# Layer 1 of a four-layer transformer kernel: value products ahead of the residual additions on GpSimd, the first value sum ahead of the transposed maxima on VectorE, two roots in one instruction

## The chip, the cores and the metric

The kernel runs on one core of one Trainium2 chip. The metric is the device time of one execution in microseconds (us); lower is better. TensorE (PE), VectorE (DVE), ScalarE (ACT) and GpSimd (POOL) each run their own list of instructions strictly in order; SyncE (SP) and ScalarE issue DMAs. Engines wait for each other by semaphores alone.

## What is computed

Four layers act on x of 32 batches x 256 tokens x 128 features. Each layer adds an attention branch and a feed-forward branch of the same layer norm:

```
x = L0_attn_x
xn = _layernorm(x, axis=-1)
x = x + _L0_attn_ref(xn, ...) + _L0_ffn_ref(xn, ...)
xn = _layernorm(x, axis=-1)
x = x + _L1_attn_ref(xn, ...) + _L1_ffn_ref(xn, ...)
...
```

The change lies in the first layer ("Layer 1" of its title, l == 0 in the code and called L0 here). Its feed-forward branch is itself a small block: a root-mean-square norm of xn (eps 1e-6), then, for each token by itself, an attention among that token's 16 heads of 8 features (scores of 16 x 16, softmax, sum of values), an output projection, an addition of xn, a second root-mean-square norm, and a softmax-weighted sum of 8 experts. The token's own attention has no sum over tokens, so TensorE cannot do it: GpSimd multiplies and VectorE sums.

## The kernel before, in words

**Staging.** A batch is 256 tokens: two blocks (b = 0, 1) of 128 tokens on the partitions. Each layer goes through 32 steps n, with several batches in flight: a word of an engine's list acts on batch n + k, with k fixed for each word. `VECTOR_ORDER`, `SCALAR_ORDER`, `GPSIMD_ORDER` and `ORDER` (TensorE) are these lists, written by hand; `places_in_step` and `words` merge the lists of two layers where one ends and the next begins. Nothing reorders work at run time.

**The words that matter**, in L0:
- `M0` to `M7`: TensorE makes score tiles of 128x1024 in PSUM, VectorE takes their maxima (L1092). `T0`: the maxima are transposed on TensorE (L567), ScalarE writes their high part (L855), VectorE the rest (L1099). `E0` to `E7` score again with the maxima subtracted, ScalarE takes exponentials (L835), `V` multiplies by values, `oz` (L844) copies the sums out.
- `A0` to `A3`: transposed xn, q and k, v, and the token block's q, k, v. `rest` (L1013), `high` (L809) and `middle` (L816) on VectorE and ScalarE split q and k into bfloat16 parts, `lowest` on GpSimd (L1344) makes the third. `A3` on VectorE (L1035) writes `tok`.
- The token attention: `products0` and `products1` on GpSimd (L1357; one word for each block, four instructions of 128x512 each) multiply q and k of batch n+2. VectorE sums them (`scores0`, `scores1`, L1104), takes the maximum (L1112) and subtracts it (`in0`, `in1`, L1113). ScalarE exponentiates (`tokens0`, `tokens1`, L890). `values0` and `values1` on GpSimd (L1369; four instructions of 128x512 each, batch n+1) multiply by the values, into the same buffers as the products (`B.prod[0]`, named g in the rows, and `B.prod[1]`). `mix0` and `mix1` on VectorE (L1133) sum that. `sums` (L1121, L1122) and `divide` (L1129) normalise. `products0` of the next batch may overwrite its buffer only after `mix0`.
- `F0` to `F5`: projection, second norm (`x1` on GpSimd, L1376 to L1384), gate and experts; `Y` sums all of it into `pY` on TensorE.
- `rstd` on GpSimd (L1303 to L1317) makes the layer norm's 1/sqrt and the first root-mean-square norm's factor r1 of batch n+3, `norm` (L1325, two instructions) writes xn, `base` (L1333, L1335) adds biases to x and xn for batch n+1.
- `Y`'s transfers and those of `stack` and `place` are on SyncE's queue, the loads of x on ScalarE's; neither GpSimd nor VectorE issues any.

**What ties the engines.** The three PSUM tiles of `ring` are handed out in the order of `ORDER[0]`: a tile is written again only when the tile three places earlier was read by VectorE or ScalarE. So `M1` on TensorE needs `A3` read, `F3` needs `M1` read, `F0` needs `T0` read by VectorE, `F4` needs `M3` read.

**Beginnings.** At the first word of a layer (four steps before its first batch is due) TensorE and GpSimd wait for `L.prepared`, which VectorE signals once it has scaled the layer's weights (L957 to L968).

The list of each engine that the change touches stands as follows, in L0:

```
SCALAR   A0 F0 high load on E0 middle F2 E1 router E2 E3 scale F4 E4 E5 F5 tokens0 E6 tokens1 E7 oz A2 T0
VECTOR   O0 M0 F1 rest A3 M1 mix0 M2 F3 sums mix1 gate M3 divide stats M4 finish scores0 in0 M5 scores1 in1 M6 M7 T0
GPSIMD   base values0 values1 x1 lowest products0 products1 rstd norm
```

Of the kernel before, what the change touches and what calls it, by code (L numbers as in the profile page):

```python
# [32 lines left out]
ALU = mybir.AluOpType  # L33
# [4 lines left out]
P = 128  # L38
BLK = S // P
# [16 lines left out]
DMA = 16  # L56
# [3 lines left out]
def columns(fields):  # L60
# [48 lines left out]
    "stack place store",  # L109
]  # L110
SCALAR_ORDER = [
# [4 lines left out]
]  # L116
VECTOR_ORDER = [
# [4 lines left out]
]  # L122
GPSIMD_ORDER = [
    "base values0 values1 x1 lowest products0 products1 rstd norm",
    "base rstd norm lowest",
    "base rstd norm lowest",
    "base rstd norm lowest choose",
# [51 lines left out]
def by_word(l, begin, actions):  # L179

    def run(n, word):
        if word == "begin":
            begin()
            return
        ahead, action = actions[word]
        if works(n, ahead):
            m = n + ahead
            action(m, m % 2, (NB * l + m) % 3)
    return run


def passed(engine, L, m, signal):

    K, i = (L, m) if m >= 0 else (L.before, m + NB)
    if K is not None:
        sem, count = signal(K, i)
        engine.wait_ge(sem, count)
# [19 lines left out]
def build(nc, x_in_dram, weights_dram, ints_dram, const_dram, constb_dram, out_dram, layers=LAYERS):  # L217
    with ExitStack() as ctx:
        def sb(name, shape, dt=F32):
            return ctx.enter_context(nc.sbuf_tensor(name, shape, dt))  # L220
# [17 lines left out]
        B = Names()  # L238
# [3 lines left out]
        B.x = sb("x", [P, 3, S])  # L242
        B.stats = sb("stats", [P, BLK, 6])
        B.mv = sb("mv", [P, BLK, 2])
        B.ve = sb("ve", [P, BLK])
        B.rstd = sb("rstd", [P, BLK])
        B.xn = sb("xn", [P, 2, S])
        B.xb = sb("xb", [P, 3, S])
        B.xnT = sb("xnT", [P, 3, S])
# [48 lines left out]
        c = lambda name: const[:, CONST[name][0]:CONST[name][1]]  # L298
# [4 lines left out]
        consts_loaded = sem("consts_loaded")  # L303
# [9 lines left out]
        for l in range(layers):  # L313
            q = f"L{l}_"
            TE = 6 if CAUSAL[l] else 8
            L = Names()
# [626 lines left out]
def vector_program(nc, block, B, layer_state, full, read, c, w_loaded, consts_loaded, constb, constb_ready):  # L943
    @block.vector
    def _(dve):
# [3 lines left out]
        def layer(L):  # L949
            l, w = L.l, L.w  # L950
# [180 lines left out]
            def token_mix(n, p, b):  # L1131
                dve.wait_ge(L.value_ready, PIECES * (2 * n + b) + PIECES)
                dve.tensor_reduce(B.mix[:, p, b * D:(b + 1) * D], B.prod[b].rearrange("p (a g) -> p a g", g=H),  # L1133
                                  AX.X, ALU.add).then_inc(L.value_read, 1)
# [106 lines left out]
            def last_sum(m, p, s):  # L1241
# [8 lines left out]
            actions = {  # L1250
                "stats": (3, ln_stats), "A1": (2, rotate), "rest": (2, remainder), "A2": (2, values_in),
                "A3": (2, token_qkv), "T0": (1, max_low), "O0": (-1, lambda m, p, s: normalise(m)),
                "finish": (-1, last_sum)}
            for k in range(L.TE):
                actions[f"M{k}"] = (1, lambda m, p, s, k=k: maxima(m, k))
            if l == 0:
                actions.update({
                    "scores0": (2, lambda m, p, s: token_scores(m, p, 0)), "scores1": (2, lambda m, p, s: token_scores(m, p, 1)),
                    "in0": (2, lambda m, p, s: token_softmax_in(m, p, 0)), "in1": (2, lambda m, p, s: token_softmax_in(m, p, 1)),
                    "sums": (1, lambda m, p, s: token_sums(m, p)), "divide": (1, lambda m, p, s: token_divide(m, p)),  # L1260
                    "mix0": (1, lambda m, p, s: token_mix(m, p, 0)), "mix1": (1, lambda m, p, s: token_mix(m, p, 1)),
                    "F1": (0, x1), "F3": (0, lambda m, p, s: gate_in(m)), "gate": (0, lambda m, p, s: gate_out(m))})
            if l in (1, 2):
                for k in range(8):
# [14 lines left out]
def gpsimd_program(nc, block, B, layer_state, read, c, consts_loaded, cleared, w_loaded):  # L1279
    @block.gpsimd  # L1280
    def _(pool):
# [13 lines left out]
        def layer(L):  # L1295
            l, w = L.l, L.w
            power = c("neghalf")[:, 0:BLK]

            def rstd(m, q, s):
                pool.wait_ge(consts_loaded, 2 * DMA)  # L1300
                pool.wait_ge(L.ln_stats, 2 * m + 2)
                passed(pool, L, m - 1, lambda K, i: (K.rstd_ready, i + 1))
                pool.tensor_scalar(B.ve[:, :], B.mv[:, :, 1], 1e-5, None, ALU.add).then_inc(L.ln_var, 1)  # L1303
                pool.wait_ge(L.ln_var, m + 1)
                passed(pool, L, m - 1, lambda K, i: (K.xn_ready, i + 1))
                pool.tensor_tensor(B.rstd[:, :], B.ve[:, :], power, ALU.pow).then_inc(L.rstd_ready, 1)
                if l == 0:
                    need(pool, L.r_ready, m)
                    pool.wait_ge(L.rstd_ready, m + 1)
                    pool.tensor_tensor(B.sv[:, 1, :], B.rstd[:, :], B.rstd[:, :], ALU.mult).then_inc(L.sv_ready, 1)  # L1310
                    pool.wait_ge(L.sv_ready, 3 * m + 1)
                    pool.tensor_tensor(B.sv[:, 1, :], B.sv[:, 1, :], B.mv[:, :, 1], ALU.mult).then_inc(L.sv_ready, 1)
                    pool.wait_ge(consts_loaded, 2 * DMA)
                    pool.wait_ge(L.sv_ready, 3 * m + 2)
                    pool.tensor_scalar(B.sv[:, 1, :], B.sv[:, 1, :], 1e-6, None, ALU.add).then_inc(L.sv_ready, 1)
                    pool.wait_ge(L.sv_ready, 3 * m + 3)
                    pool.tensor_tensor(B.r1[:, q, :], B.sv[:, 1, :], power, ALU.pow).then_inc(L.r_ready, 1)  # L1317

            def norm(m, p, s):

                pool.wait_ge(consts_loaded, 2 * DMA)
                pool.wait_ge(L.rstd_ready, m + 1)
                passed(pool, L, m - 2, lambda K, i: (K.xb_ready, i + 1))
                for b in range(BLK):
                    t = pool.tensor_scalar(B.xn[:, p, b * D:(b + 1) * D], B.x[:, s, b * D:(b + 1) * D],  # L1325
                                           B.mv[:, b, 0:1], B.rstd[:, b:b + 1], ALU.subtract, ALU.mult)
                t.then_inc(L.xn_ready, 1)

            def base(m, p, s):

                pool.wait_ge(L.xn_ready, m + 1)
                passed(pool, L, m - 3, lambda K, i: (K.residual_done, i + 1))
                t = pool.tensor_tensor(B.xb[:, s, :], B.x[:, s, :], w("bo"), ALU.add)  # L1333
                if l == 0:
                    t = pool.tensor_tensor(B.x1b[:, p, :], B.xn[:, p, :], w("bo2"), ALU.add)  # L1335
                if l == 3:
                    t.then_inc(L.pool_sum, 1)
                    pool.wait_ge(L.pool_sum, m + 1)
                    t = pool.tensor_tensor(B.xb[:, s, :], B.xb[:, s, :], B.xn[:, p, :], ALU.add)
                t.then_inc(L.xb_ready, 1)  # L1340
# [45 lines left out]
            def choose(m, q, s):  # L1386
# [10 lines left out]
                "products0": (2, lambda m, p, s: score_products(m, p, 0)), "products1": (2, lambda m, p, s: score_products(m, p, 1)),  # L1397
                "x1": (0, second_norm),
                "values0": (1, lambda m, p, s: value_products(m, p, 0)), "values1": (1, lambda m, p, s: value_products(m, p, 1)), "choose": (1, choose)}
            return by_word(l, lambda: pool.wait_ge(L.prepared, 2 if l == 0 else 1), actions)  # L1400

        along(GPSIMD_ORDER, [layer(L) for L in layer_state])

# [166 lines left out]
```

## Time and profile before

| | |
|---|---|
| median of 3 runs | 3767.43 us (3763.75 to 3767.9) |
| profiled execution: its time, its span | 3770.01 us, 3768.2 us |
| PE busy | 3341.3 us (89%) |
| DVE busy | 2728.5 us (72%) |
| ACT busy | 1938.7 us (51%) |
| POOL busy | 1391.9 us (37%) |
| mean granted TensorE clock | 0.987 |

The shares are means over four unlike layers. L0 runs over roughly the first 1040 us; there POOL is busy 9 tenths of every slice, and in the rest 1 or 2 tenths. In the rows a start is in us from the start of the span, then the duration, the engine, the line, out<-in, and in brackets the idle time of the engine before the instruction and what ended it. "x4" merges four instructions. An instruction of VectorE that has to wait for something other than a semaphore shows that wait in its own duration.

### The profile page before, as it was taken

How to read it: one execution, taken by the hardware profiler on the slowest of the kernel's cores; microseconds unless marked ns; L12 is line 12 of the kernel's file. 1: busy time of each engine (PE TensorE's matmuls, PEld its weight loads, DVE VectorE, ACT ScalarE, POOL GpSimd, SP SyncE). 2: the span in 40 equal slices, each digit the busy share in tenths (PEclk: the TensorE clock that was granted, in tenths of full speed). 3: DMA queues.
4: the chain of work that ended last, by engine and by line, in shares of the span. 5: the costliest groups of instructions: out<-in, count | busy, mean ns of one | idle time of the engine just before them, and what ended most of it. 6: DMA issues, size and time to landing. Idle time of an engine off the chain costs nothing. (4 is left out here: it accounts for less than half of the span.)

```text
span 3768.2 us, 77067 instructions
## 1 busy us (share of the span) xinstructions
PE 3341.3 (89%) x28932; PEld 2429.0 (64%) x28932; DVE 2728.5 (72%) x5481; ACT 1938.7 (51%) x3233; POOL 1391.9 (37%) x1677
## 2 busy tenths in 40 slices
PE   2888888888889999998898999999999889999998
PEld 1455555555567777776676666676666667777776
DVE  5888888888856666666677677667667756777775
ACT  0555555555555555555444444444444445666665
POOL 8999999998712122121110110011011012222221
PEclk7999999999999999999999999999999999999999
DMA  2111111111123322222111111111111112222221
GB/s 74 48 51 51 51 50 48 48 48 48 42 59 92 90 66 70 69 65 63 34 49 45 44 45 40 32 36 44 32 35 42 34 30 67 72 72 76 72 73 48
DMA packets 369986, 203.00 MB, mean 54 GB/s; under 512 B 26960, under 2 KB 367056, under 8 KB 369488
## 3 DMA queue, kind: packets, MB, share of 16 engines
q1 hardware_dynamic: 347088, 181.29, 17.5%
q10 hardware_dynamic: 22528, 16.79, 1.5%
q8 instruction: 231, 3.78, 0.4%
q14 instruction: 139, 1.14, 0.1%
HBM read 28.10 MB, written 16.78 MB: 12 GB/s over the span
## 5 line engine op out<-in xcount | busy, mean ns | idle before, releaser
L1092 DVE TENSOR_REDUCE nm<-ring 128x4 f32<-128x1024 f32 (+1 forms) x896 | 1086.4, 1218 | 270.6 <-PE ring L511 253.8
L835 ACT ACTIVATE prob<-ring 128x1024 f32<-128x1024 f32 x896 | 913.0, 1029 | 581.5 <-PE ring L511 575.9
L511 PE MATMUL ring<-QS,KS 128*128 128x256 bf16 (+1 forms) x4096 | 590.9, 260 | 102.2 <-DVE acc L1146 46.9
L511 PE MATMUL ring<-KS,QS 126*128 126x256 bf16 x4096 | 595.7, 260 | 62.8 <-DVE nm L1092 31.6
L511 PE MATMUL ring<-xnT,w_even 128*128 128x256 f32 x2176 | 519.1, 385 | 32.5 <-DVE nm L1092 19.2
L511 PEld LDWEIGHTS ring<-QS,KS 128*128 128x128 bf16 x4096 | 353.0, 98 | 255.2 <-DVE acc L1146 64.3
L511 PE MATMUL pOZ<-prob,V 128*32 128x256 f32 (+1 forms) x8192 | 489.7, 359 | 19.9 <-ACT prob L835 19.9
L511 PE MATMUL ring<-constb_sb 128*128 128x256 bf16 x2048 | 479.3, 275 | 27.3 <-DVE nm L1092 13.4
L511 PEld LDWEIGHTS ring<-KS,QS 126*128 126x128 bf16 x4096 | 361.2, 98 | 198.4 <-DVE nm L1092 42.1
L511 PEld LDWEIGHTS ring<-xnT,w_even 128*128 128x128 f32 x2176 | 397.6, 191 | 106.2 <-DVE nm L1092 28.1
L1344 POOL TENSOR_TENSOR parts<-res,parts 128x512 bf16<-128x512 f32 x128 | 148.4, 1159 | 639.7 <-ACT parts L816 639.7
L886 ACT ACTIVATE sg<-ring 128x512 f32<-128x512 f32 x320 | 176.8, 552 | 329.2 <-PE ring L511 328.8
L1333 POOL TENSOR_TENSOR xb<-x,w_even 128x256 f32<-128x256 f32 x64 | 46.6, 728 | 788.2 <-DVE xo L1232 751.6
L1194 DVE TENSOR_TENSOR g<-ring,sg 128x512 f32<-128x512 f32 (+1 forms) x256 | 168.0, 656 | 230.9 <-ACT sg L886 230.8
L511 PEld LDWEIGHTS pOZ<-prob,V 128*32 128x32 f32 x8192 | 208.5, 109 | 187.5 <-issue 73.6
L1303 POOL TENSOR_SCALAR ve<-mv 128x2 f32<-128x2 f32 x128 | 29.5, 230 | 724.9 <-issue 720.8
L511 PEld LDWEIGHTS ring<-constb_sb 128*128 128x128 bf16 x2048 | 178.3, 97 | 149.2 <-DVE nm L1092 54.9
L511 PE MATMUL ring<-w_even,sg 128*128 128x512 f32 (+2 forms) x512 | 172.3, 456 | 49.9 <-DVE nm L1092 38.7
L511 PE MATMUL ring<-xnT,w_odd 128*128 128x256 f32 (+1 forms) x832 | 209.1, 383 | 1.1 <-ACT xnT L798 1.1
L1325 POOL TENSOR_SCALAR xn<-x,mv,rstd 128x128 f32<-128x128 f32 x256 | 202.7, 800 | 15.9 <-issue 15.9
L511 PE MATMUL ring<-w_even,g 128*128 128x128 f32 (+1 forms) x2048 | 203.5, 285 | 0.0
L511 PEld LDWEIGHTS ring<-w_even,g 128*128 128x128 f32 (+1 forms) x2048 | 183.5, 191 | 29.4 <-issue 13.6
(175 smaller groups left out, 5207.8 us busy)
## 6 DMA issues: line engine op xcount, KB each, us to landing
QS<-parts SPq DMA_DIRECT2D x1152, 64.0 KB
KS<-parts SPq DMA_DIRECT2D x1152, 64.0 KB
xres<-xo SPq DMA_DIRECT2D x96, 128.0 KB, 1.9
x<-xres ACTq DMA_DIRECT2D x96, 128.0 KB, 2.0
x<-x_dram ACTq DMA_DIRECT2D x32, 128.0 KB, 2.1
QS<-nmT SPq DMA_DIRECT2D x256, 8.0 KB, 1.8
out_dram<-xo SPq DMA_DIRECT2D x32, 128.0 KB, 2.0
w_even<-w_dram SPq DMA_DIRECT2D x4, 505.0 KB, 3.7
```

The costliest lines, as they stand in the source:

```text
L511: return pe.matmul(out, lhsT, rhs, start=start, stop=stop, skip_group_check=loose)
L835: act.activation(B.prob[:, k % PROBS, :], tile[:, :], ACT.Exp, scale=SCALE).then_inc(done, 1)
L886: act.activation(B.sg[:, k % 2, 0:width], tile[:, 0:width], ACT.Silu).then_inc(L.gated, 1)
L1092: dve.tensor_reduce(B.nm[:, b, h0:h0 + heads], tile[:, :].rearrange("p (h k) -> p h k", k=keys), AX.X, ALU.max, negate=True).then_inc(done, 1)
L1194: dve.tensor_tensor(g, tile[:, BANK:BANK + width], B.sg[:, k % 2, 0:width], ALU.mult).then_inc(done, 1)
L1303: pool.tensor_scalar(B.ve[:, :], B.mv[:, :, 1], 1e-5, None, ALU.add).then_inc(L.ln_var, 1)
L1325: t = pool.tensor_scalar(B.xn[:, p, b * D:(b + 1) * D], B.x[:, s, b * D:(b + 1) * D], B.mv[:, b, 0:1], B.rstd[:, b:b + 1], ALU.subtract, A ...
L1333: t = pool.tensor_tensor(B.xb[:, s, :], B.x[:, s, :], w("bo"), ALU.add)
L1344: pool.tensor_tensor(B.parts[:, q, :, 2, :], B.res[:, :, :], B.parts[:, q, :, 1, :], ALU.subtract)\
```

## The change

`tokens0` goes ahead of `F5` on ScalarE. `mix0` on VectorE leaves its place behind `M1` and goes to the end of the step before, behind `M7` and ahead of `T0` (so it acts on batch n+2 there). `values0` goes ahead of `base` on GpSimd. `rstd` in L0 makes both variances, ve and (1 + 1e-6) ve + 1e-11, takes both roots in one instruction of 128x4, and gets r1 by two multiplications: five instructions for six. GpSimd's wait for `L.prepared` moves from the layer's first word to the first batch's `base`, in all layers.

```
 SCALAR_ORDER = [
-    "A0 F0 high load on E0 middle F2 E1 router E2 E3 scale F4 E4 E5 F5 tokens0 E6 tokens1 E7 oz A2 T0",
+    "A0 F0 high load on E0 middle F2 E1 router E2 E3 scale F4 E4 E5 tokens0 F5 E6 tokens1 E7 oz A2 T0",
...
 VECTOR_ORDER = [
-    "O0 M0 F1 rest A3 M1 mix0 M2 F3 sums mix1 gate M3 divide stats M4 finish scores0 in0 M5 scores1 in1 M6 M7 T0",
+    "O0 M0 F1 rest A3 M1 M2 F3 sums mix1 gate M3 divide stats M4 finish scores0 in0 M5 scores1 in1 M6 M7 mix0 T0",
...
 GPSIMD_ORDER = [
-    "base values0 values1 x1 lowest products0 products1 rstd norm",
+    "values0 base values1 x1 lowest products0 products1 rstd norm",
...
-        B.ve = sb("ve", [P, BLK])
-        B.rstd = sb("rstd", [P, BLK])
+        B.ve = sb("ve", [P, 2, BLK])
+        B.rstd = sb("rstd", [P, 2, BLK])
...
-                    "mix0": (1, lambda m, p, s: token_mix(m, p, 0)), "mix1": (1, lambda m, p, s: token_mix(m, p, 1)),
+                    "mix0": (2, lambda m, p, s: token_mix(m, p, 0)), "mix1": (1, lambda m, p, s: token_mix(m, p, 1)),
...
-                pool.tensor_scalar(B.ve[:, :], B.mv[:, :, 1], 1e-5, None, ALU.add).then_inc(L.ln_var, 1)
-                pool.wait_ge(L.ln_var, m + 1)
+                kinds = 2 if l == 0 else 1
+                pool.tensor_scalar(B.ve[:, 0, :], B.mv[:, :, 1], 1e-5, None, ALU.add).then_inc(L.ln_var, 1)
+                if l == 0:
+                    pool.tensor_scalar(B.ve[:, 1, :], B.mv[:, :, 1], 1.0 + 1e-6, 1e-11, ALU.mult, ALU.add).then_inc(L.ln_var, 1)
+                pool.wait_ge(L.ln_var, kinds * (m + 1))
                 passed(pool, L, m - 1, lambda K, i: (K.xn_ready, i + 1))
-                pool.tensor_tensor(B.rstd[:, :], B.ve[:, :], power, ALU.pow).then_inc(L.rstd_ready, 1)
+                pool.tensor_tensor(B.rstd[:, 0:kinds, :], B.ve[:, 0:kinds, :],
+                                   c("neghalf")[:, 0:kinds * BLK].rearrange("p (a b) -> p a b", b=BLK), ALU.pow)\
+                    .then_inc(L.rstd_ready, 1)
                 if l == 0:
                     need(pool, L.r_ready, m)
                     pool.wait_ge(L.rstd_ready, m + 1)
-                    pool.tensor_tensor(B.sv[:, 1, :], B.rstd[:, :], B.rstd[:, :], ALU.mult).then_inc(L.sv_ready, 1)
-                    pool.wait_ge(L.sv_ready, 3 * m + 1)
-                    pool.tensor_tensor(B.sv[:, 1, :], B.sv[:, 1, :], B.mv[:, :, 1], ALU.mult).then_inc(L.sv_ready, 1)
-                    pool.wait_ge(consts_loaded, 2 * DMA)
-                    pool.wait_ge(L.sv_ready, 3 * m + 2)
-                    pool.tensor_scalar(B.sv[:, 1, :], B.sv[:, 1, :], 1e-6, None, ALU.add).then_inc(L.sv_ready, 1)
-                    pool.wait_ge(L.sv_ready, 3 * m + 3)
-                    pool.tensor_tensor(B.r1[:, q, :], B.sv[:, 1, :], power, ALU.pow).then_inc(L.r_ready, 1)
+                    pool.tensor_tensor(B.sv[:, 1, :], B.ve[:, 0, :], B.rstd[:, 0, :], ALU.mult).then_inc(L.sv_ready, 1)
+                    pool.wait_ge(L.sv_ready, m + 1)
+                    pool.tensor_tensor(B.r1[:, q, :], B.sv[:, 1, :], B.rstd[:, 1, :], ALU.mult).then_inc(L.r_ready, 1)
...
             def base(m, p, s):
 
                 pool.wait_ge(L.xn_ready, m + 1)
+                if m == 0:
+                    pool.wait_ge(L.prepared, 2 if l == 0 else 1)
...
-            return by_word(l, lambda: pool.wait_ge(L.prepared, 2 if l == 0 else 1), actions)
+            return by_word(l, lambda: None, actions)
```

## Rows read from the trace of the kernel before

**Rows 1.** Busy time by engine in a stretch of steady L0: columns PE, PEld, DVE, ACT, POOL
```profile
300.00:600.00 300.00, 260.43 (x2031) 165.58 (x2032) 263.70 (x397) 174.97 (x411) 279.17 (x316) 1.00 0.18 50
```

**Rows 2.** Timeline of POOL over one step, 600 to 632 us
```profile
602.83 0.64 POOL L1335 TENSOR_TENSOR shared<-xn,w_even 128x256 f32<-128x256 f32 x1
603.54 5.01 POOL L1369 TENSOR_TENSOR g<-qk,tok 128x512 f32<-128x512 f32 x4
...
615.63 1.16 POOL L1344 TENSOR_TENSOR parts<-res,parts 128x512 bf16<-128x512 f32 x1
618.02 4.94 POOL L1357 TENSOR_TENSOR g<-tok 128x512 f32<-128x512 f32 x4 [1.23 <-DVE mix L1133]
622.92 5.14 POOL L1357 TENSOR_TENSOR prod<-tok 128x512 f32<-128x512 f32 x4
628.02 0.24 POOL L1303 TENSOR_SCALAR ve<-mv 128x2 f32<-128x2 f32 x1
...
630.98 1.58 POOL L1325 TENSOR_SCALAR xn<-x,mv,rstd 128x128 f32<-128x128 f32 x2
```

**Rows 3.** Timeline of DVE over the same step
```profile
600.42 2.28 DVE L1104 TENSOR_REDUCE qk<-prod 128x256 f32<-128x2048 f32 x1
...
603.18 0.57 DVE L1113 TENSOR_TENSOR qk<-qk,am 128x256 f32<-128x256 f32 x1
603.68 2.34 DVE L1092 TENSOR_REDUCE nm<-ring 128x4 f32<-128x1024 f32 x2
608.26 0.41 DVE L1099 TENSOR_TENSOR nmT<-ring,nmT 16x256 bf16<-16x256 f32 x1 [2.24 <-ACT nmT L855]
...
614.46 1.23 DVE L1092 TENSOR_REDUCE nm<-ring 128x4 f32<-128x1024 f32 x1 [0.71 <-PE ring L511]
615.60 2.28 DVE L1133 TENSOR_REDUCE mix<-g 128x128 f32<-128x2048 f32 x1
617.79 1.22 DVE L1092 TENSOR_REDUCE nm<-ring 128x4 f32<-128x1024 f32 x1
...
622.90 1.22 DVE L1092 TENSOR_REDUCE nm<-ring 128x4 f32<-128x1024 f32 x1
624.04 0.42 DVE L1129 TENSOR_TENSOR mix<-mix,am 128x256 f32<-128x256 f32 x1
...
629.33 0.42 DVE L1113 TENSOR_TENSOR shared<-shared,am 128x256 f32<-128x256 f32 x1
...
630.81 2.28 DVE L1104 TENSOR_REDUCE shared<-prod 128x256 f32<-128x2048 f32 x1
```

**Rows 4.** Timeline of PE over the same step
```profile
615.83 0.58 PE L511 MATMUL ring<-w_even,sg 128*128 128x8 f32 x4 [0.66 <-DVE nm L1092]
616.27 0.60 PE L511 MATMUL ring<-KS,QS 126*128 126x256 bf16 x4
...
622.25 0.61 PE L511 MATMUL ring<-KS,QS 126*128 126x256 bf16 x4
```

**Rows 5.** Timeline of ACT over the same step
```profile
602.99 0.47 ACT L890 ACTIVATE qk<-qk 128x256 f32<-128x256 f32 x1
...
614.39 0.62 ACT L816 ACTIVATE parts<-res 128x512 bf16<-128x512 f32 x1
...
628.22 1.99 ACT L835 ACTIVATE prob<-ring 128x1024 f32<-128x1024 f32 x2
```

**Rows 6.** Timeline of DVE in the first steps, 0 to 125 us
```profile
47.85 1.12 DVE L1113 TENSOR_TENSOR qk<-qk,am 128x256 f32<-128x256 f32 x1
...
69.62 7.18 DVE L1129 TENSOR_TENSOR mix<-mix,am 128x256 f32<-128x256 f32 x1
```

**Rows 7.** Timeline of POOL in the same stretch
```profile
45.00 5.08 POOL L1357 TENSOR_TENSOR prod<-tok 128x512 f32<-128x512 f32 x4
...
71.64 4.88 POOL L1357 TENSOR_TENSOR prod<-tok 128x512 f32<-128x512 f32 x4
```

**Rows 8.** Groups of POOL instructions, 0 to 1100 us
```profile
L1306 POOL TENSOR_TENSOR rstd<-ve,const_sb 128x2 f32<-128x2 f32 x36 | 25.5, 709 | 3.0
...
L1310 POOL TENSOR_TENSOR sv<-rstd 128x2 f32<-128x2 f32 x32 | 6.3, 198 | 4.5
```

**Rows 9.** Who waited for whom, POOL, the whole span
```profile
POOL xb L1333 <- DVE w_odd L964: 7.2, 1, 7.2
```

More of the change, by code:

```diff
@@ L1325, in norm @@
                     t = pool.tensor_scalar(B.xn[:, p, b * D:(b + 1) * D], B.x[:, s, b * D:(b + 1) * D],
-                                           B.mv[:, b, 0:1], B.rstd[:, b:b + 1], ALU.subtract, ALU.mult)
+                                           B.mv[:, b, 0:1], B.rstd[:, 0, b:b + 1], ALU.subtract, ALU.mult)
                 t.then_inc(L.xn_ready, 1)
```

## The prediction, made before the changed kernel was run

> **What bounds the kernel now.** First the busy time by stretch: only L0, the first 1040 of 3768 us, is touched in earnest, and there three engines are nearly full: POOL 279 of 300 us, DVE 264, PE 260 [rows 1]. Such shares do not say which one sets the pace, so next come the timelines of one step. A step is 30.39 us long: scores1 on DVE starts at 600.42 and again at 630.81 [rows 3]. All 28 or so full steps of L0 look like it, so 0.1 us per step is 2.8 us of the total.
>
> POOL waits 1.23 us in each step, for mix0, before products0 [rows 2]. So POOL is not the bound. DVE waits 2.24 us ahead of T0, for ACT, and 0.71 us ahead of M1, for PE [rows 3]. What the reader is to see is the piece between M1 and M3. PE can write F3 only when DVE has read M1, and waits 0.66 us for that; then it writes M2 and goes on without a gap until M3, which begins at 622.25 and is ready at 622.86 [rows 4]. DVE starts M3 at 622.90 [rows 3]. So M1 to M3 takes PE as long as it takes DVE, and mix0, which DVE does in that stretch, is done beside PE's work. From M3 to M7 DVE has no idle time at all; it finishes M7 at 606.02 (next step: 636.41), and then comes the gap ahead of T0.
>
> **mix0 moves.** It leaves a stretch where PE would not be faster without it: M2 can't start before PE has it, 616.27 + 0.60 = 616.87, against 617.79 now, and M3 stays at 622.90. Gain there: none; DVE idles instead, ahead of M2 and M3. It enters the gap ahead of T0. Start to start it takes 617.79 - 615.60 = 2.19 us [rows 3], and the gap is 2.24. Two instructions on end overlap by 0.08 us, so mix0 runs from 636.33 to T0's new start at 638.52; T0 starts now at 608.26 + 30.39 = 638.65. That is 0.13 us sooner. From T0 to M3 (608.26 to 622.90, 14.64 us) every link hangs on T0: F0 on PE needs its tile, A1 and A3 follow, then rest, tok, M1. So the step becomes 13.43 (M3 to mix0) + 2.19 + 14.64 = 30.26 us, all of it DVE's list and the PE links in between. mix0 itself waits for nothing, if values0 is done by 636.33 (below).
>
> **tokens0 moves.** ACT has finished E4 and E5 at 628.22 + 1.99 = 630.21 [rows 5] and in0 is done at 629.75 [rows 3]. tokens0 (0.47 us) then runs in the time in which ACT waits for PE's F5, and no longer between F5 and E6. The chain F5, E6, E7, oz, T0 on ACT gets some 0.35 us shorter, but T0 now waits for DVE, so this is worth nothing by itself. What it does is free values0: it may start at about 630.7 and not at 603.54 + 30.39 = 633.93 [rows 2].
>
> **POOL's list.** products0 has no mix0 to wait for (it was read half a step before); lowest must wait for middle on ACT, which ends at 614.39 + 0.62 = 615.01 [rows 5]. So lowest runs 615.03 to 616.15, products0 from 616.15, products1 from 621.05 (4.9 us each, 1.225 us apiece for the four instructions), where they begin now at 618.02 and 622.92 [rows 2]. In rstd an addition and a root go and a two-step addition comes. The 128x2 root takes 709 ns and a 128x2 product 198 [rows 8], so a 128x4 root costs between 0.71 us (width is free) and 0.71 + 0.51 = 1.22 us (all beyond a product is by column); no row has another width, and I take 1.22, since 128x2 products are nearly all fixed cost and the root's excess is then its arithmetic. rstd, now 630.98 - 628.02 = 2.96 us [rows 2], takes about 2.35 (1.85 at the other end). Either way POOL is done with norm at 630.2 or sooner and waits for tokens0. values0 ends near 635.9, 0.4 us or more ahead of mix0; base (1.4 us), values1 and x1 follow and end near 614.4 of the next step, ahead of middle. POOL has slack everywhere, so the shorter rstd is hidden behind the wait for tokens0 and gives nothing but in the first step (0.6 us). The additions for xb and x1b come 5 us later in the list and are still done before F1 on DVE needs them.
>
> **What the moves collide with.** Here is the term that decides. divide (L1129) and in0, in1 (L1113) read two operands from SBUF. Undisturbed they take 0.42 us. At 47.85 one takes 1.12 us: POOL's four products run from 45.00, one each 1.22 us, and the next ends at 48.6 [rows 6, 7]. At 603.18 in1 takes 0.57: POOL's addition ends at 603.47 [rows 2, 3]. At 69.62 one takes 7.18 us, until POOL's last product at 76.52 [rows 6, 7]. So such an instruction waits for the end of the POOL instruction that is running (and once for a whole chain of them). The Trainium skill, "SBUF — State Buffer", section "Who interferes with whom", says that a VectorE instruction with two SBUF inputs contends with a GpSimd instruction that reads SBUF, and that the pair of ports is locked for a whole instruction; it says too that a reduction, as mix0 is, never contends on this chip. By that rule, the trace agrees (7.18 and 1.12 us against 0.42).
>
> Now each step has 0.15 us of it in all: divide comes at 624.04, just as POOL's first piece ends (624.15), in0 falls among the tiny instructions of rstd. After the change POOL is 1.87 us ahead at products1. Its pieces end at 622.3, 623.5, 624.7; divide comes at 624.04 and waits to 624.6: 0.56 us. in0 then comes at 629.9; the second half of norm ends at 630.15 at my price of the root: 0.15 us (none at the low one). values0 starts 0.55 us after in0 ends, in1 comes 3.8 us after in0 ends, that is 3.26 us into values0, whose third piece ends at 3.6: 0.33 us. For each, the ends are 0 (now: divide) and one piece, 1.2 us. All three lie between M3 and mix0, where DVE has no gap left to swallow them: the 2.24 us ahead of T0 that hid such things is taken by mix0. Step: 30.26 - 0.15 + 0.56 + 0.15 + 0.33 = 31.15 us, 0.76 more than now; over 28 steps +21 us.
>
> **The ends.** The 7.18 us at 69.62 delay all that follows on DVE, and the first T0 with it. In the new order DVE stands before M0 until values0 of batch 0 is done (some 3.5 us later than now), wins most of that back at M2, and reaches divide at about 69.4, again amid POOL's products. With a wait of one piece T0 comes some 4 us sooner than now; with the long wait again, at the same time. Of about eight such meetings in different positions one was long, so I take 4 us off. GpSimd's wait for the weights of the second layer, 7.2 us at 936 us [rows 9], goes, but mix0 there had slack; it pushed products0 by 3.3 us and one in0 by 1 us: -1 us. In layers 2 to 4 POOL would have stood waiting for the residual anyway: 0.
>
> **Sum.** +21 - 4 - 1 = +16 us, on the profiled execution's own 3770.0 us; that lies 2.6 us above the median of the runs, so against the median: 3767.4 + 16 = 3784.
>
> **Rivals.**
> - The meetings stay as cheap as now (0 to 0.15 us a step), because POOL's pieces end where DVE arrives. For it: the present schedule shows exactly that at divide. Against: three positions would have to fall well at once, and POOL's start is pinned to middle. Step 30.11 to 30.26, so -8 to -4 us, and with the ends -13 to -9: 3755 to 3759. This is the side opposite to my forecast. Chance 0.22.
> - Half way, 0.3 to 0.6 us in all: step 30.4 to 30.7, 0 to +9, with the ends -5 to +4: about 3767. Chance 0.2.
> - The long wait recurs. If divide in every step stays shut out until products1 is through (626.0), it loses 1.9 us and not 0.56: +1.3 a step, +37 more, 3821; if it strikes only some steps, 3795 to 3810. For: 7.18 us once, among back-to-back products, as here. Against: 47.85, the same kind of meeting, waited for one piece. Chance 0.1.
> - The change does not do what it says: values0 late, so that DVE stands before mix0 with T0 behind it, and behind that place, E0 and F0. From 0.4 us of delay on it counts one for one; 0.4 us more than that would be +11 us, about 3779 without the collisions. Against: tokens0 is done at 630.7 to 631.0 and needs nothing that is late. Chance 0.03.
>
> My forecast, 0.7 to 1.5 us of meetings a step (3774 to 3797), keeps 0.45.
>
> **How the numbers follow.** A measurement here tells 0.2% (7.5 us) from no change. Faster by more: the first rival, 0.22. Within: the second and the edge of mine, 0.22. Slower: the rest, 0.56. The range goes from 3757, in the first rival, to 3808, in the third.
>
> **What would show it.** Right: no idle time of DVE ahead of T0; idle time ahead of M2 and M3, for PE; POOL products0 waiting for ACT's middle by way of lowest, never for mix0; L1129 with a median near 1 us and L1113 in the second half of the step near 0.75; steps of 31.2 us. Wrong: L1129 and L1113 at 0.42 and steps of 30.2 or less; M3 on DVE ahead of 7.2 us after M1, which would mean that PE had room there; or L1133 of mix0 waiting for L1369.

## The result, and the profile after

| | before | after |
|---|---|---|
| median of the runs taken side by side (5 each) | 3765.34 us (3761.9 to 3767.9) | 3785.87 us (3783.72 to 3786.37) |
| ratio, 95% interval | | 1.0053 (1.0039 to 1.0068) |
| profiled execution: its time, its span | 3770.01 us, 3768.2 us | 3784.33 us, 3782.5 us |
| step of L0 | 30.39 us | 30.94 us |

The change makes the kernel 20.5 us (0.53%) slower; forecast were +16 us and 3784. The page after, its busy time by engine, and the stretch that answers to [rows 1] (columns PE, PEld, DVE, ACT, POOL):

```profile
PE 3343.2 (88%) x28932; PEld 2428.4 (64%) x28932; DVE 2746.4 (73%) x5481; ACT 1939.7 (51%) x3233; POOL 1378.5 (36%) x1645
```

```profile
300.00:600.00 300.00, 254.33 (x1961) 160.22 (x1962) 264.70 (x381) 171.33 (x403) 266.82 (x298) 0.99 0.17 47
```

POOL's busy time fell by 12 us in that stretch and that of DVE rose by 1, and yet the step grew. So the shares don't hold the answer; the timeline of DVE over one step does, from M3 (606.18) to the next M3 (637.11):

```profile
602.78 2.23 DVE L1133 TENSOR_REDUCE mix<-prod 128x128 f32<-128x2048 f32 x1
...
606.18 1.23 DVE L1092 TENSOR_REDUCE nm<-ring 128x4 f32<-128x1024 f32 x1 [0.91 <-PE ring L511]
607.33 0.59 DVE L1129 TENSOR_TENSOR mix<-mix,am 128x256 f32<-128x256 f32 x1
...
612.78 0.48 DVE L1113 TENSOR_TENSOR qk<-qk,am 128x256 f32<-128x256 f32 x1
...
617.08 1.02 DVE L1113 TENSOR_TENSOR qk<-qk,am 128x256 f32<-128x256 f32 x1
618.02 2.34 DVE L1092 TENSOR_REDUCE nm<-ring 128x4 f32<-128x1024 f32 x2
620.29 2.27 DVE L1133 TENSOR_REDUCE mix<-g 128x128 f32<-128x2048 f32 x1
622.48 0.40 DVE L1099 TENSOR_TENSOR nmT<-ring,nmT 16x256 bf16<-16x256 f32 x1
...
631.11 1.23 DVE L1092 TENSOR_REDUCE nm<-ring 128x4 f32<-128x1024 f32 x1 [1.22 <-PE ring L511]
...
637.11 1.23 DVE L1092 TENSOR_REDUCE nm<-ring 128x4 f32<-128x1024 f32 x1 [0.91 <-PE ring L511]
653.42 0.40 DVE L1099 TENSOR_TENSOR nmT<-ring,nmT 16x256 bf16<-16x256 f32 x1
```

The 2.24 us of idle time ahead of T0 [rows 3] are gone: mix0 stands there. DVE now idles 1.22 us ahead of M2 and 0.91 us ahead of M3, for PE, and from M3 to T0 it has no gap. T0 to M3 takes 637.11 - 622.48 = 14.63 us, M3 to T0 622.48 - 606.18 = 16.30, against 15.75 before. Three instructions in that piece take longer than their undisturbed 0.42 us: divide 0.59, in0 0.48, in1 1.02, 0.83 us in all. Without them the step would be 30.11; with them it is 30.94. POOL in the same step:

```profile
605.15 5.12 POOL L1359 TENSOR_TENSOR prod<-tok 128x512 f32<-128x512 f32 x4 [0.72 <-DVE mix L1133]
...
610.93 1.02 POOL L1309 TENSOR_TENSOR rstd<-ve,const_sb 128x4 f32<-128x4 f32 x1
...
612.55 1.58 POOL L1325 TENSOR_SCALAR xn<-x,mv,rstd 128x128 f32<-128x128 f32 x2
614.10 5.13 POOL L1371 TENSOR_TENSOR g<-qk,tok 128x512 f32<-128x512 f32 x4
```

products0 no longer waits for mix0, but products1 waits 0.72 us for mix1 (602.78 to 605.01 above). values0 follows norm without a wait, and in1 at 617.08 falls into its third piece.

Not all steps are like this one. Twice in this execution in1 waited much longer, as this row of DVE and that of POOL beside it show for the first of them:

```profile
239.35 3.53 DVE L1113 TENSOR_TENSOR qk<-qk,am 128x256 f32<-128x256 f32 x1
```

```profile
236.36 4.95 POOL L1371 TENSOR_TENSOR g<-qk,tok 128x512 f32<-128x512 f32 x4
...
241.96 0.63 POOL L1337 TENSOR_TENSOR shared<-xn,w_even 128x256 f32<-128x256 f32 x1
```

It ends at 242.88, so it was let in at about 242.5, when POOL had done all of values0 and both instructions of base (the last row, to 242.59). Those two steps take 33.64 us each and the ones behind them 31.31 and 31.70: 6.5 us in all. The first steps, DVE and then POOL:

```profile
70.06 5.73 DVE L1129 TENSOR_TENSOR mix<-mix,am 128x256 f32<-128x256 f32 x1
...
89.63 0.40 DVE L1099 TENSOR_TENSOR nmT<-ring,nmT 16x256 bf16<-16x256 f32 x1
```

```profile
65.74 4.91 POOL L1359 TENSOR_TENSOR g<-tok 128x512 f32<-128x512 f32 x4
70.61 4.90 POOL L1359 TENSOR_TENSOR prod<-tok 128x512 f32<-128x512 f32 x4
```

**The ledger**, by how much later each T0 comes than the same T0 before: first T0 -0.14 us (89.63 against 89.77), second -0.85; then 27 steps by 0.55 us are 14.9 and the two long waits 6.5, which, less some 0.3 us by which one step of before was longer, brings it to +20.3 at 962.78. The last step of L0 gives 2.1 back (30.99 us, before 33.05), so L0 ends at +17.9. In the later layers another 3.6 go, but every other profile of this study, before_rstd with the old orders too, is 2.4 to 5.2 us shorter there than that one profile of before, which lay 4.7 us above its median: no sign of an effect of the change. The medians lie 20.5 us apart, 2.6 more than L0 accounts for; with one profiled execution of each kernel that rest is not placed.

### The profile page after: what moved, and what is told of

Its sections match the earlier page's. It is cut to its first block and busy times, and to the rows that moved or that the text cites. A ratio compares the mean times of both kernels' runs of the same rounds, so it can differ in the third digit from the quotient of the medians.

```text
span 3782.5 us, 77004 instructions
## 1 busy us (share of the span) xinstructions
PE 3343.2 (88%) x28932; PEld 2428.4 (64%) x28932; DVE 2746.4 (73%) x5481; ACT 1939.7 (51%) x3233; POOL 1378.5 (36%) x1645
```

## The experiments

Three sets, each beside runs of the kernel before on the same chip: before was 3766.24 us (24 runs) in the first, 3766.29 (20) in the second, 3767.36 (23) in the third. Each time is the median of 5 to 12 runs, with the lowest and the highest in brackets; each profile is of one of them. A step is the distance of two T0 in steady L0.

### First set: is it DVE's list, and is it the instructions with two inputs?

**mix0_back.** The changed kernel with mix0 where it was before, all else kept.

```diff
- ... A3 M1 M2 F3 ... M6 M7 mix0 T0      "mix0": (2, ...)
+ ... A3 M1 mix0 M2 F3 ... M6 M7 T0      "mix0": (1, ...)
```

> The changed kernel with mix0 alone put back behind M1 on VectorE (batch n+1). Theory (VectorE's two-input instructions wait for GpSimd's between M3 and T0, and only mix0's new place leaves no gap to swallow that): the gap ahead of T0 is back and takes the waits of divide, in0 and in1; the step is then set by ScalarE's chain F5, E6, E7, oz, T0, which is 0.35 us shorter without tokens0, so about 30.05 us; over 28 steps 10 us less than the kernel before, 3750 to 3760 us. Rival (values0 ahead of base, or the other new places on GpSimd, cost the time by themselves): it stays above 3775 us with steps of 30.8 us or more.

Measured: 3755.35 us (3754.1 to 3757.05), ratio 0.9972 (0.9961 to 0.9983), step 30.09. DVE:

```profile
626.98 1.09 DVE L1113 TENSOR_TENSOR shared<-shared,am 128x256 f32<-128x256 f32 x1
628.00 2.34 DVE L1092 TENSOR_REDUCE nm<-ring 128x4 f32<-128x1024 f32 x2
631.75 0.41 DVE L1099 TENSOR_TENSOR nmT<-ring,nmT 16x256 bf16<-16x256 f32 x1 [1.41 <-ACT nmT L855]
```

in1 takes as long as in the changed kernel (1.09 against 1.02), but T0 still has 1.41 us of idle time ahead of it, and the wait disappears in it. So the move of mix0 is what costs, 3785.87 - 3755.35 = 30.5 us (ratios 1.0053 and 0.9972), and the rest of the change is a gain of 11.

**one_input.** The changed kernel with in0, in1 and divide replaced by instructions of the same size that read one input. It leaves out the subtraction of the token maxima and the division by the sums.

```diff
-                dve.tensor_tensor(att, att, ... ALU.subtract)
+                dve.tensor_reduce(B.att[p][:, b, :], B.att[p][:, b, :].unsqueeze(2), AX.X, ALU.max)
...
-                dve.tensor_tensor(mix, mix, am, ALU.mult)
+                dve.tensor_reduce(B.mix[:, p, :], B.mix[:, p, :].unsqueeze(2), AX.X, ALU.max)
```

> The changed kernel, with the subtraction of the maximum in in0 and in1 and the division in divide left out: each becomes a reduction over an axis of one element, of the same 128x256 size, with one input from SBUF. Theory: 0.83 us of waits a step go, and the three waits of 2.7 to 5.3 us in all; steps of 30.0 to 30.15 us instead of 30.94; 28 x 0.83 + 6 + 5 = 34 us less than the changed kernel, about 3752 us, below the kernel before. Rival (the 2.2 us of mix0 itself on VectorE's path are the cost, whatever the inputs of the others): steps stay at 30.7 us or more, above 3775 us.

Measured: 3754.75 us (3752.14 to 3760.92), ratio 0.9971 (0.9959 to 0.9984), step 30.09. All instructions of line 1129, with lowest, median and highest duration in ns:

```profile
L1129 DVE TENSOR_REDUCE mix<-mix x32: 407/409/411, 69.9 to 1015.2; 128x256 f32<-128x256 f32 x32
```

Not one of them waits, at the start either, with POOL's work as it was. With their waits goes the whole loss, and more: 31 us less than the changed kernel, of which 28 x 0.85 = 24 in the step and the rest for the most part in the long waits: 6.5 us of in1, and 3.3 at the start, where the first T0 comes at 86.36 and not 89.63. One step near the end of L0 gives 2.9 of it back (36.52, in the changed kernel 33.59). The start:

```profile
84.15 2.29 DVE L1133 TENSOR_REDUCE mix<-g 128x128 f32<-128x2048 f32 x1 [2.42 <-POOL g L1371]
86.36 0.40 DVE L1099 TENSOR_TENSOR nmT<-ring,nmT 16x256 bf16<-16x256 f32 x1
```

mix0 with its 2.2 us still stands ahead of T0 here, so it is not its length that costs.

**before_one_input.** The same edit in the kernel before; it leaves out the same.

> The kernel before, with the same three instructions replaced by one-input reductions. Theory: its 0.15 us of waits lie ahead of a gap of 2.24 us, so the step stays at 30.38 us; only the 7.18 us at the start go, which brings T0 of the first step 4 to 6 us forward: 3759 to 3763 us. Rival (such instructions cost time wherever they stand): each step is shorter by what it is in the changed kernel, 0.5 us or more, 3750 us or less.

Measured: 3758.54 us (3755.6 to 3763.3), ratio 0.9979 (0.9970 to 0.9988). The first T0 comes at 83.03 and not 89.77, the step stays 30.38. So before the change these waits cost the 6.7 us of the start and nothing in a steady step.

**stats_divide.** An attempt to keep the change and mend it: stats goes into DVE's new idle time ahead of M2, divide into that ahead of M3.

```diff
- ... M1 M2 F3 sums mix1 gate M3 divide stats M4 ...
+ ... M1 stats M2 F3 sums mix1 gate divide M3 M4 ...
```

> The changed kernel, with stats moved ahead of M2 and divide ahead of M3 on VectorE, into the idle time of 1.22 and 0.91 us there. Theory: 0.74 + 0.51 us leave the stretch from M3 to T0, so that VectorE alone would allow 29.7 us; the step is then set by ScalarE's chain into T0 at about 30.05 us, with some 0.3 us of idle time ahead of T0 again; 3752 to 3762 us. Rival (VectorE's list between M3 and T0 is not what sets the step): 3780 us or more.

Measured: 3769.03 us (3765.58 to 3771.28), ratio 1.0007 (0.9998 to 1.0016), step 30.51 and not 30.05, and the time 7 us above the range expected. DVE and then POOL:

```profile
624.45 1.51 DVE L1129 TENSOR_TENSOR mix<-mix,am 128x256 f32<-128x256 f32 x1
625.88 2.34 DVE L1092 TENSOR_REDUCE nm<-ring 128x4 f32<-128x1024 f32 x2
```

```profile
624.41 5.10 POOL L1359 TENSOR_TENSOR prod<-tok 128x512 f32<-128x512 f32 x4 [0.73 <-DVE mix L1133]
```

The end of mix1 releases products1, and on DVE only the two short instructions of gate stand between mix1 and divide. The first piece of products1 begins 0.04 us ahead of divide, which waits the whole piece, 1.09 us, and pushes M3 from some 625.45 to 625.88. Here the expectation missed the wait of divide: right behind the event that starts POOL, an instruction with two inputs meets nearly the whole of a piece.

### Second set: what each word is worth, and the long waits

**before_tokens0.** The kernel before with tokens0 ahead of F5 on ScalarE, one word moved.

```diff
- ... E4 E5 F5 tokens0 E6 ...
+ ... E4 E5 tokens0 F5 E6 ...
```

> The kernel before, with tokens0 alone moved ahead of F5 on ScalarE. Theory: its step is set by ScalarE's chain F5, E6, E7, oz, T0, which gets 0.30 to 0.35 us shorter, so the gain of mix0_back is this one word's: steps of 30.04 to 30.1 us, 28 x 0.3 = 8 us less, 3756 to 3760 us. Rival (the other parts, the order on GpSimd or the root, carry the gain of mix0_back): steps stay at 30.38 us, 3764 us or more.

Measured: 3755.92 us (3755.36 to 3757.77), ratio 0.9975 (0.9964 to 0.9985), step 30.08. DVE:

```profile
598.81 0.57 DVE L1113 TENSOR_TENSOR qk<-qk,am 128x256 f32<-128x256 f32 x1
603.58 0.41 DVE L1099 TENSOR_TENSOR nmT<-ring,nmT 16x256 bf16<-16x256 f32 x1 [1.93 <-ACT nmT L855]
```

T0 waited for ScalarE's chain, and that chain became 0.31 us shorter: as the prediction said of it (0.35). It is "worth nothing by itself" only where T0 stands behind mix0. This one word holds the gain that mix0_back showed.

**tokens0_late.** The changed kernel with tokens0 behind F5 again.

```diff
- ... E4 E5 tokens0 F5 E6 ...
+ ... E4 E5 F5 tokens0 E6 ...
```

> The changed kernel with tokens0 put back behind F5. Theory: values0 then starts 0.4 us after F5's end and not ahead of F5, mix0 waits for it on VectorE and T0 stands behind mix0: F5's end to T0 becomes 0.4 + 5.15 + 0.1 + 2.2 us, steps of about 33 us, 28 x 2 = 55 to 60 us more than the changed kernel, about 3840 us. Rival (values0 has room to spare, tokens0's place does not matter to it): within 5 us of the changed kernel.

Measured: 3877.78 us (3877.19 to 3879.45), ratio 1.0296 (1.0282 to 1.0310), steps of 34.1 us; expected were 33 and about 3840. DVE, then PE, then the stretches (columns PE, PEld, DVE, ACT, POOL, granted clock, DMA):

```profile
602.89 2.29 DVE L1133 TENSOR_REDUCE mix<-g 128x128 f32<-128x2048 f32 x1 [2.56 <-POOL g L1371]
605.10 0.40 DVE L1099 TENSOR_TENSOR nmT<-ring,nmT 16x256 bf16<-16x256 f32 x1
```

```profile
605.64 0.66 PE L641 MATMUL ring<-const_sb,mix 128*128 128x128 f32 x2 [2.73 <-DVE nmT L1099]
606.10 1.06 PE L511 MATMUL ring<-KS,QS 126*128 126x256 bf16 x4
```

```profile
602.00:605.00 3.00, 0.72 (x5) 0.42 (x4) 2.11 (x1) 0.65 (x3) 3.00 (x4) 1.00 0.00 0
605.00:608.00 3.00, 2.36 (x11) 2.10 (x12) 1.99 (x5) 0.38 (x1) 3.00 (x4) 0.54 0.07 20
608.00:612.00 4.00, 3.58 (x17) 2.24 (x16) 3.23 (x9) 1.53 (x3) 3.04 (x6) 0.92 0.24 71
```

The rival "values0 late" is real: without the earlier tokens0, mix0 waits 2.56 us with T0 behind it. M3 to T0 took 18.37 us, as expected (33 - 14.63 = 18.4). The 1.1 us more are in T0 to M3, 15.77 instead of 14.63: PE had been idle for 2.73 us, and then the granted clock was 0.54, near the lower of its two levels, 1.2 GHz, so that the four matmuls of M0 took 1.06 us instead of 0.60; in the next stretch it was 0.92. The Trainium skill, "TensorE: Matmul & The Clock Gate", part 1, says that the throttled clock is the default and that activity releases it; the trace agrees.

**gapped.** The changed kernel, in which each piece of products and values waits for the end of the piece ahead of it.

```diff
+                        need(pool, L.score_ready, PIECES * (2 * m + b) + i // part)
                         pool.tensor_tensor(out, qh, kg, ALU.mult).then_inc(L.score_ready, 1)
...
+                        need(pool, L.value_ready, PIECES * (2 * m + b) + i // part)
                         pool.tensor_tensor(out, ah, vd, ALU.mult).then_inc(L.value_ready, 1)
```

> The changed kernel, with a wait between any two of GpSimd's product instructions (each waits on the semaphore of the one before). Theory of the long waits (VectorE is shut out while GpSimd's next instruction is already there when the last ends): the 5.7 us in the first divide falls to 1.6 us or less, the 3.5 us cases of in1 do not come, every wait is one piece at most; the step stays near 30.9 us (30.7 to 31.3, since the pieces move by up to 0.3 us against in1): 3770 to 3785 us. Rival (the long waits have nothing to do with the pieces following each other at once): the first divide still takes over 4 us.

Measured: 3776.28 us (3774.92 to 3778.56), ratio 1.0028 (1.0017 to 1.0039), step 30.70. No long wait anywhere in the profiled L0 (1.43 us at most), as the expectation had it; whether the added waits are the reason stays open, since base_first below has no long wait either and does not have them. DVE at the start and in a steady step:

```profile
71.17 0.41 DVE L1129 TENSOR_TENSOR mix<-mix,am 128x256 f32<-128x256 f32 x1
...
87.36 2.29 DVE L1133 TENSOR_REDUCE mix<-g 128x128 f32<-128x2048 f32 x1 [3.66 <-POOL g L1373]
89.56 0.40 DVE L1099 TENSOR_TENSOR nmT<-ring,nmT 16x256 bf16<-16x256 f32 x1
...
611.78 2.29 DVE L1133 TENSOR_REDUCE mix<-g 128x128 f32<-128x2048 f32 x1 [0.22 <-POOL g L1373]
```

The first T0 nevertheless comes no sooner (89.56 against 89.63): DVE is early, and mix0 then waits 3.66 us for values0, which the added waits have made later: it ends at 87.33. In one_input, which has neither them nor the long wait, it ends at 84.12, and T0 comes 3.3 us sooner than in the changed kernel. So with mix0 ahead of T0 the end of values0 sets the first T0 once divide is short, and what is won there is 3.3 us.

**mix0_back_gapped.** mix0_back and gapped together.

```diff
- ... M1 M2 F3 ... M7 mix0 T0            "mix0": (2, ...)
+ ... M1 mix0 M2 F3 ... M7 T0            "mix0": (1, ...)
...
+                        need(pool, L.score_ready, ...)
...
+                        need(pool, L.value_ready, ...)
```

> mix0_back with the same waits between GpSimd's product instructions. Theory: the step stays at 30.09 us, for VectorE has 1.4 us to spare ahead of T0 and GpSimd 1.5 us ahead of products0, and the long wait in the first divide (6.9 us) falls to 1.6 us or less, which brings the first T0 4 to 6 us forward: 3748 to 3753 us, the fastest of all. Rival (the waits cost GpSimd its slack): 3756 us or more, steps above 30.2 us.

Measured: 3773.42 us (3772.26 to 3774.61), ratio 1.0018 (1.0009 to 1.0027). The start is as expected (first T0 at 85.11, 4.7 us sooner), the step is not: 30.83 instead of 30.09. DVE and ACT in one step:

```profile
636.87 1.44 DVE L1113 TENSOR_TENSOR shared<-shared,am 128x256 f32<-128x256 f32 x1
```

```profile
638.34 0.42 ACT L890 ACTIVATE shared<-shared 128x256 f32<-128x256 f32 x1 [1.15 <-DVE shared L1113]
```

POOL's pieces have shifted, so that divide waits 0.56 us and in1 1.02, and ScalarE waits 1.15 us for in1 in front of tokens1, with E7 and oz, and so T0, behind it. The cover ahead of T0 does not swallow waits that hold up ScalarE's chain. How much of the 0.74 us that is, gapped_tokens1 below tells: 0.19.

### Third set: which version keeps the gain

**stats_only.** The changed kernel with stats alone moved ahead of M2.

```diff
- ... M1 M2 F3 sums mix1 gate M3 divide stats M4 ...
+ ... M1 stats M2 F3 sums mix1 gate M3 divide M4 ...
```

> The changed kernel with stats alone moved ahead of M2 on VectorE, divide left behind M3. Theory: 0.74 us leave the stretch from M3 to T0 and the waits of divide, in0 and in1 stay 0.17, 0.06 and 0.6 us, so the step is 30.94 - 0.74 = 30.20 us (30.1 to 30.3), 20 us less than the changed kernel and up to 6 more if the two long waits of in1 do not come: 3760 to 3767 us. Rival (the stretch from M3 to T0 is not what sets the step, stats_divide gained by another way): above 3775 us.

Measured: 3756.39 us (3751.92 to 3758.16), ratio 0.9967 (0.9954 to 0.9979), step 30.17. stats reads one input and fits into the 1.22 us in which DVE stands for PE; the piece without gaps, and the step with it, gets 0.77 us shorter. That is 0.74 for stats, 0.19 and 0.06 for shorter waits of in1 and in0, less some 0.2 for which mix0 now waits: it begins at 631.28, when values0 has ended (631.25). in1 takes 0.83 us and at most 1.24, without the long waits of the changed kernel; the first divide took 5.00. The time came out 3.6 us below the range expected: 28 x 0.77 and the 6.5 of the long waits make 28 us off the changed kernel, where 26 were expected at most.

**base_first.** The changed kernel with base ahead of values0, as it was.

```diff
- "values0 base values1 x1 lowest ...",
+ "base values0 values1 x1 lowest ...",
```

> The changed kernel with base ahead of values0 again on GpSimd. Theory: values0 ends 1.37 us later, 0.3 to 0.4 us after VectorE is done with M7, so mix0 waits for it; in1 waits 0.7 us; steps of 31.3 to 31.4 us, 12 us more than the changed kernel, 3792 to 3802 us. Rival (values0 has room to spare): within 3 us of the changed kernel.

Measured: 3790.02 us (3782.64 to 3796.69), ratio 1.0059 (1.0046 to 1.0072), step 31.21. values0 comes 1.3 us later, which puts in1 in its second piece and the end of values0 behind that of M7. DVE and then POOL:

```profile
614.01 1.09 DVE L1113 TENSOR_TENSOR qk<-qk,am 128x256 f32<-128x256 f32 x1
615.02 2.34 DVE L1092 TENSOR_REDUCE nm<-ring 128x4 f32<-128x1024 f32 x2
617.48 2.29 DVE L1133 TENSOR_REDUCE mix<-g 128x128 f32<-128x2048 f32 x1
```

```profile
612.30 5.14 POOL L1371 TENSOR_TENSOR g<-qk,tok 128x512 f32<-128x512 f32 x4
```

The order of values0 is worth 0.27 us a step (31.21 against 30.94). Only 0.07 of it is in1's longer wait. The rest, some 0.19, is mix0 waiting for values0: values0 ends at 617.44 and mix0 begins at 617.48, 0.12 us behind the end of M7, where in the changed kernel it begins 0.07 us ahead of that end. So mix0 waits, as expected, but for less (0.3 to 0.4 were expected); for the step 31.3 to 31.4 were expected, and for the time 3792 to 3802. This profiled execution has no long wait at all, not even at the first divide (0.80 us); the five runs lie further apart (3782.64 to 3796.69) than those of any other version but gapped_tokens1.

**before_rstd.** The kernel before with the new rstd alone.

```diff
+                pool.tensor_scalar(B.ve[:, 1, :], B.mv[:, :, 1], 1.0 + 1e-6, 1e-11, ALU.mult, ALU.add)
+                pool.tensor_tensor(B.rstd[:, 0:kinds, :], B.ve[:, 0:kinds, :], ..., ALU.pow)
...
-                    pool.tensor_tensor(B.r1[:, q, :], B.sv[:, 1, :], power, ALU.pow)
+                    pool.tensor_tensor(B.r1[:, q, :], B.sv[:, 1, :], B.rstd[:, 1, :], ALU.mult)
```

> The kernel before, with the new rstd alone. Theory: GpSimd has 1.23 us to spare in each step, so 0.77 us less work on it changes no step: 30.38 us, 3762 to 3768 us. Rival (GpSimd's 93% busy share sets the pace): 28 x 0.77 = 21 us less.

Measured: 3767.59 us (3765.16 to 3770.47), ratio 1.0000 (0.9992 to 1.0009), step 30.38. POOL:

```profile
628.41 0.22 POOL L1304 TENSOR_SCALAR ve<-mv 128x2 f32<-128x2 f32 x1
...
628.99 1.02 POOL L1309 TENSOR_TENSOR rstd<-ve,const_sb 128x4 f32<-128x4 f32 x1
...
630.61 1.58 POOL L1325 TENSOR_SCALAR xn<-x,mv,rstd 128x128 f32<-128x128 f32 x2
```

2.20 us from its start to norm, 0.76 less than before [rows 2], worth nothing by itself, as expected.

**gapped_tokens1.** mix0_back_gapped with tokens1 behind E7, so that in1 holds up nothing on ScalarE.

```diff
- ... tokens0 F5 E6 tokens1 E7 oz ...
+ ... tokens0 F5 E6 E7 tokens1 oz ...
```

> mix0_back_gapped with tokens1 moved behind E7 on ScalarE. Theory: what made its step 30.83 us is in1's wait of 1.02 us, which reached T0 by way of ScalarE, as E7 stood behind tokens1 there and tokens1 waited 1.16 us for in1; behind E7 it does not, so the step is 30.05 to 30.15 us, and the first T0 is 4 to 5 us earlier than in the kernel before: 3748 to 3754 us, the fastest of all. Rival (GpSimd's added waits cost the 0.74 us in another way): steps above 30.5 us, 3765 us or more.

Measured: median 3764.93 us, ratio 0.9981 (0.9969 to 0.9993), but of the 12 runs five lie at 3750.62 to 3751.92 and seven at 3763.77 to 3770.44. The profiled one (3767.62) has steps of 30.64, where 30.05 to 30.15 were expected, and 3748 to 3754 us; DVE and PE in it:

```profile
634.09 1.45 DVE L1113 TENSOR_TENSOR shared<-shared,am 128x256 f32<-128x256 f32 x1
635.47 2.34 DVE L1092 TENSOR_REDUCE nm<-ring 128x4 f32<-128x1024 f32 x2
638.85 0.41 DVE L1099 TENSOR_TENSOR nmT<-ring,nmT 16x256 bf16<-16x256 f32 x1 [1.04 <-ACT nmT L855]
```

```profile
637.96 0.38 PE L567 MATMUL ring<-const_sb,nm 128*16 128x128 f32 x2 [0.47 <-DVE nm L1092]
```

in1 waits 1.03 us and divide 0.56. With tokens1 out of the way the step is 0.19 us shorter than in mix0_back_gapped, not 0.74. Now T0 hangs on M7: it ends at 637.81, PE transposes the maxima at 637.96, ScalarE writes their high part, T0 follows at 638.85. M7 to T0 takes 1.04 us along this chain, so the idle time of 1.4 us ahead of T0 was never free in full. M3 to T0 is 15.99 us here and 30.09 - 14.63 = 15.46 in mix0_back: of 1.6 us of waits 1.1 are swallowed and 0.5 are not. By an estimate from the times, the five lower runs would fit a step of about 30.07 ((3767.6 - 3751.7) / 28 = 0.57 us less), that is, meetings at least 0.5 us cheaper; no profile of such a run was taken, so this is not shown, and what makes one execution fall on the one side or the other stays open.

## Why the prediction was right, and where its steps were not

The forecast, slower because three instructions meet POOL's pieces in a stretch without gaps, holds: mix0_back and one_input each take away the whole loss by a different edit. Point by point:

- **M1 to M3 on PE gives nothing back.** Right. DVE stands 1.22 and 0.91 us ahead of M2 and M3; T0 to M3 is 14.63 us, forecast 14.64.
- **The arithmetic of the step.** Right: 30.26 - 0.15 = 30.11 without meetings, and 30.09 in one_input.
- **What the meetings cost.** The mechanism is right, the terms are not. Divide was sized 0.56 us and measured 0.17, in0 0.15 and 0.06, in1 0.33 and 0.60: 1.04 forecast, 0.83 measured, so the step is +0.55 and not +0.76. Two things moved the pieces. "products1 from 621.05", right behind products0, overlooked that products1 must wait for mix1 (0.72 us in every step); divide, which comes at 607.33, then meets not its third piece but its second, which ends at 607.63. And norm ends at 614.13, after tokens0 (613.79), so values0 starts by norm's end and not by that of tokens0, as the text had it, and its third piece ends 0.73 us after in1 comes, where the text had 0.34.
- **The root of 128x4.** Taken at 1.22 us, measured 1.02, between the ends of 0.71 and 1.22; from rstd's first instruction to norm 2.19 us (610.36 to 612.55), forecast 2.35.
- **tokens0.** Right: 0.31 us off ScalarE's chain (forecast 0.35), nothing for the sum, and values0 depends on it (2.56 us in tokens0_late).
- **"POOL has slack everywhere".** Half right. values0 ends at 619.23, 1.06 us ahead of mix0, so nothing waits for it, but that is all the slack there is: 1.3 us more ahead of it, in base_first, and mix0 waits 0.19 us. And POOL waits nowhere between mix1's end and values0's, so whatever shifts POOL there, a shorter rstd too, shifts the pieces that in0 and in1 meet. That the shorter rstd gives nothing is shown for the kernel before (before_rstd), not for the changed one.
- **The start, -4 us.** Missed: -0.1. The long wait came again (5.73 us), which the text had as one of two ends. Without it most of the 4 us would have come: in one_input the first T0 comes at 86.36, 3.4 us sooner than in the kernel before, though mix0 then waits 2.42 us for values0, a wait that the text did not have.
- **The end of L0, -1 us.** Measured -2.1.
- **The long waits of in1.** The sum had none; a rival had them in some steps, at 3795 to 3810. They came twice and cost 6.5 us. The prediction counts the 7.18 us of [rows 6] as agreeing with a lock for one instruction; it lasted more than five pieces of POOL, and so did not agree, as 3.53 and 5.73 do not.
- **The sum.** +21, -4 and -1 were +16. Measured are +14.9, -0.9 (the first two T0) and -2.1, and +6.5 of long waits: +18.4 by terms, +17.9 at the end of L0, and +20.5 between the medians. The case forecast, 0.7 to 1.5 us of meetings a step, is the one that came (0.83), at its low end. That 3784 came out within 2 us of 3785.87 is in good part luck: the term of the step was 6 us too large, the long waits of 6.5 us were not in the sum, of the start's 4 us next to nothing came, and the forecast stood on a median of 3767.4, where the runs side by side gave 3765.34.
- **The rivals.** Cheap meetings and half way: no, at 30.94 us a step. values0 late: not with tokens0 where the change puts it, and 112 us dearer without (tokens0_late against before). Its price, "about 3779", counts the 11 us from the kernel before and leaves out the shorter step and the ends, which by the prediction's own terms make it some 3766 to 3770.

## What to carry to other kernels

Idle time ahead of an instruction can be cover for something that waits elsewhere: before a move fills it, list the instructions of that engine that vary in duration, and ask where each would find a new gap. Then move the smallest part alone; here one word on ScalarE (before_tokens0, 3755.92 us) and the change with stats in the new idle time (stats_only, 3756.39) are both some 10 us faster than the kernel before, where the full change lost 20. To fill a gap of VectorE that starts with a release of GpSimd, take an instruction with one input.

## What the runs showed of the hardware that was not expected

- An instruction of VectorE with two SBUF inputs may be shut out for several instructions of GpSimd: 5.73 and 3.53 us in the changed kernel, 7.18 in that before [rows 6, 7], where each piece of POOL is 1.22 us. At most like meetings it is let in after one (it takes 1.02, 1.09, 1.12 us, and 0.42 undisturbed). The Trainium skill, "SBUF — State Buffer", section "Who interferes with whom", says that whoever issues first holds the shared pair for the whole instruction. The usual waits agree (0.60 and 1.09 us, at most one piece); the long ones exceed one instruction, and the measurement decides. In the profiles of the three kernels in which each piece waits for the one ahead, no such instruction of L0 took over 1.51 us; but in that of base_first none did either, without that. What sets it off stays open.
- That wait between pieces is cheap: in the timeline of gapped four pieces take 5.29 to 5.43 us, in the changed kernel 4.93 to 5.13, some 0.1 us apiece.
- One kernel can have two times without a change in its text: gapped_tokens1 at 3751 and at 3767 us. The five runs of stats_only part too, 3751.92 and 3752.21 from 3756.39 to 3758.16. What parts them stays open.
